# Two homes for h, and the lower halves of the turned tokens on GpSimd

### What is the reference?

```python
def tok(features, W1, b1, W2, b2, W3, b3):
    h = gelu(features @ W1 + b1)
    h = gelu(h @ W2 + b2)
    new_lens = sigmoid((h @ W3 + b3)[..., 0])
    new_lens = new_lens / sum(new_lens, axis=1) * (T / 2)
    return interp_weights(new_lens) @ features        # the warp: 750 -> 375 tokens

h = tok(x, ...)
h = h + attn(layernorm(h), ...)    # attn ends in an RMS norm
h = h + ffn(layernorm(h), ...)     # top-1 of 16 experts
```

### What was edited?

`h` gets two buffers that alternate by row, and `hres` with its copy is gone: `residual` reads the row's own home, and ScalarE's `take_h` waits for the residual of two rows back in place of the previous row's `xn` and copy. The subtraction that makes `xTl` for rows 1 to 7 moves from VectorE's list to GpSimd's, behind `norm3` and ahead of `counts` (for row 1 it is GpSimd's first call of the list); row 0's stays on VectorE. The lists, which were built from `step`, `opening` and `ending`, are now written out, the other calls in the order that they had.

```diff
-        h = sb("h", [TP, GJ, C])
-        hres = sb("hres", [TP, GJ, C])
+        h_homes = [sb(f"h_home{i}", [TP, GJ, C]) for i in range(2)]
...
+        def h_of(b):
+
+            return h_homes[b % 2]
...
 @block.gpsimd
+            def x_lo_next(m):
+
+                for i in range(2):
+                    after(pool, c_xth, m + 1, i + 1)
+                    after(pool, c_l1, m, 8)
+                    pool.tensor_tensor(xTl[:, i, 0:HALF], xTf[:, i, :], xTh[:, i, 0:HALF], ALU.subtract).then_inc(c_xtl.sem, 1)
...
+            x_lo_next(0)
+            differences(0, None)
+            sigmoid_pow(0, None)
+            differences(1, 0)
+            norm1(0, None)
+            x_lo_next(1)
+            sigmoid_pow(1, 0)
...
+            norm1(3, 2)
+            norm2(2, 1)
+            norm3(2, 1)
+            x_lo_next(4)
+            counts(2, 1)
...
 @block.scalar
             def take_h(b, prev):
                 after(act, c_warp, b, 1)
-                if prev is not None:
-                    after(act, c_xn, prev, 1)
-                    after(act, c_hres, prev, 1)
-                copy(h[:].rearrange("p j c -> p (j c)"), bank_warp(b)[0:TP, 0:GJ * C]).then_inc(c_h.sem, 1)
+                if b >= 2:
+                    after(act, c_h2, b - 2, 1)
+                copy(h_of(b)[:].rearrange("p j c -> p (j c)"), bank_warp(b)[0:TP, 0:GJ * C]).then_inc(c_h.sem, 1)
...
 @block.vector
-            def keep_h(b, prev):
-                after(dve, c_h, b, 1)
-                if prev is not None:
-                    after(dve, c_h2, prev, 1)
-                vec.tensor_copy(hres[:], h[:]).then_inc(c_hres.sem, 1)
...
-                    vec.bn_stats(st[:, j, :], h[:, j, :]).then_inc(c_bn.sem, 1)
+                    vec.bn_stats(st[:, j, :], h_of(b)[:, j, :]).then_inc(c_bn.sem, 1)
...
-                    last = vec.scalar_tensor_tensor(h2[:, j, :], o[:, j, :], rs2[:, 1, j:j + 1], hres[:, j, :], ALU.mult, ALU.add)
+                    last = vec.scalar_tensor_tensor(h2[:, j, :], o[:, j, :], rs2[:, 1, j:j + 1], h_of(b)[:, j, :], ALU.mult, ALU.add)
...
                 if f is not None:
                     query_max(f, before(f), 0)
-                if m is not None:
-                    x_lo_next(m)
                 if f is not None:
                     key_max(f, before(f), 0)
                     query_max(f, before(f), 1)
-                    keep_h(f, before(f))
```

More of the change, by code:

```diff
@@ new lines, in _ @@
+            x_lo_next(5)
+            counts(3, 2)
+            sigmoid_pow(5, 4)
+            scatter(3, 2)
+            differences(6, 5)
+            norm1(5, 4)
+            norm2(4, 3)
+            norm3(4, 3)
+            x_lo_next(6)
+            counts(4, 3)
+            sigmoid_pow(6, 5)
+            scatter(4, 3)
+            norm1(6, 5)
+            norm2(5, 4)
+            norm3(5, 4)
+            counts(5, 4)
+            differences(7, 6)
+            scatter(5, 4)
+            norm1(7, 6)
@@ L1028, in _ @@
             act.wait_ge(s_b1, 16)
-            pipeline(opening, step, ending)
+            gelu1(0, None, 0, 0)
+            gelu1(0, None, 0, 1)
+            h1_upper_first(0)
+            gelu1(0, None, 0, 2)
+            gelu1(0, None, 0, 3)
+            h1_upper_first(1)
+            gelu1(0, None, 1, 0)
+            gelu1(0, None, 1, 1)
+            gelu1(0, None, 1, 2)
+            x_hi_next(0)
+            gelu1(0, None, 1, 3)
+            gelu1(1, 0, 0, 0)
+            h1_upper(0, None, 1)
@@ new lines, in _ @@
+            gelu2(0, 0)
+            gelu2(0, 1)
+            gelu1(1, 0, 0, 1)
+            gelu1(1, 0, 0, 2)
+            gelu1(1, 0, 0, 3)
+            gelu2(0, 2)
+            h1_upper(1, 0, 0)
+            gelu2(0, 3)
+            gelu2(0, 4)
+            gelu2(0, 5)
+            gelu1(1, 0, 1, 0)
+            gelu2(1, 0)
+            gelu1(1, 0, 1, 1)
+            gelu1(1, 0, 1, 2)
+            gelu1(1, 0, 1, 3)
+            x_hi_next(1)
+            h1_upper(1, 0, 1)
+            take_h(0, None)
@@ new lines, in _ @@
+            take_qt(0, None, 1)
+            take_qt(0, None, 2)
+            h1_upper(2, 1, 1)
+            gelu2(2, 0)
+            take_h(1, 0)
+            xn_hi(1, 0)
+            memory_keys(1, 0)
+            gelu2(2, 1)
+            x_hi_next(2)
+            take_v(1, 0, 0)
+            take_v(1, 0, 1)
+            take_v(1, 0, 2)
+            take_xft(0, None)
+            query_exp(1, 0)
+            memory_keys(1, 1)
+            gelu2(2, 2)
+            memory_keys(1, 2)
+            gelu2(2, 3)
@@ new lines, in _ @@
+            key_exp(1, 0, 0)
+            memory_keys(1, 3)
+            query_exp(1, 1)
+            query_exp(1, 2)
+            route_exp(0, None)
+            key_exp(1, 0, 1)
+            key_exp(1, 0, 2)
+            key_exp(1, 0, 3)
+            gelu2(2, 4)
+            gelu1(3, 2, 0, 0)
+            gelu2(2, 5)
+            gelu1(3, 2, 0, 1)
+            take_kt(1, 0, 0)
+            gelu1(3, 2, 0, 2)
+            take_kt(1, 0, 1)
+            take_kt(1, 0, 2)
+            gelu1(3, 2, 0, 3)
@@ new lines, in _ @@
+            gelu1(3, 2, 1, 0)
+            h1_upper(3, 2, 0)
+            take_ctx(1, 0)
+            gelu1(3, 2, 1, 1)
+            gelu1(3, 2, 1, 2)
+            take_qt(1, 0, 0)
+            gelu1(3, 2, 1, 3)
+            take_qt(1, 0, 1)
+            take_qt(1, 0, 2)
+            h1_upper(3, 2, 1)
+            gelu2(3, 0)
+            take_h(2, 1)
+            xn_hi(2, 1)
+            memory_keys(2, 0)
+            gelu2(3, 1)
+            x_hi_next(3)
+            take_v(2, 1, 0)
+            take_v(2, 1, 1)
@@ new lines, in _ @@
+            take_v(2, 1, 2)
+            take_xft(1, 0)
+            query_exp(2, 0)
+            memory_keys(2, 1)
+            gelu2(3, 2)
+            memory_keys(2, 2)
+            gelu2(3, 3)
+            key_exp(2, 1, 0)
+            memory_keys(2, 3)
+            query_exp(2, 1)
+            query_exp(2, 2)
+            route_exp(1, 0)
+            key_exp(2, 1, 1)
+            key_exp(2, 1, 2)
+            key_exp(2, 1, 3)
+            gelu2(3, 4)
+            gelu1(4, 3, 0, 0)
+            gelu2(3, 5)
@@ new lines, in _ @@
+            take_h(3, 2)
+            xn_hi(3, 2)
+            memory_keys(3, 0)
+            gelu2(4, 1)
+            x_hi_next(4)
+            take_v(3, 2, 0)
+            take_v(3, 2, 1)
+            take_v(3, 2, 2)
+            take_xft(2, 1)
+            query_exp(3, 0)
+            memory_keys(3, 1)
+            gelu2(4, 2)
+            memory_keys(3, 2)
+            gelu2(4, 3)
+            key_exp(3, 2, 0)
+            memory_keys(3, 3)
+            query_exp(3, 1)
+            query_exp(3, 2)
@@ new lines, in _ @@
+            route_exp(2, 1)
+            key_exp(3, 2, 1)
+            key_exp(3, 2, 2)
+            key_exp(3, 2, 3)
+            gelu2(4, 4)
+            gelu1(5, 4, 0, 0)
+            gelu2(4, 5)
+            gelu1(5, 4, 0, 1)
+            take_kt(3, 2, 0)
+            gelu1(5, 4, 0, 2)
+            take_kt(3, 2, 1)
+            take_kt(3, 2, 2)
+            gelu1(5, 4, 0, 3)
+            gelu1(5, 4, 1, 0)
+            h1_upper(5, 4, 0)
+            take_ctx(3, 2)
+            gelu1(5, 4, 1, 1)
@@ new lines, in _ @@
+            gelu1(5, 4, 1, 2)
+            take_qt(3, 2, 0)
+            gelu1(5, 4, 1, 3)
+            take_qt(3, 2, 1)
+            take_qt(3, 2, 2)
+            h1_upper(5, 4, 1)
+            gelu2(5, 0)
+            take_h(4, 3)
+            xn_hi(4, 3)
+            memory_keys(4, 0)
+            gelu2(5, 1)
+            x_hi_next(5)
+            take_v(4, 3, 0)
+            take_v(4, 3, 1)
+            take_v(4, 3, 2)
+            take_xft(3, 2)
+            query_exp(4, 0)
+            memory_keys(4, 1)
@@ new lines, in _ @@
+            gelu2(5, 2)
+            memory_keys(4, 2)
+            gelu2(5, 3)
+            key_exp(4, 3, 0)
+            memory_keys(4, 3)
+            query_exp(4, 1)
+            query_exp(4, 2)
+            route_exp(3, 2)
+            key_exp(4, 3, 1)
+            key_exp(4, 3, 2)
+            key_exp(4, 3, 3)
+            gelu2(5, 4)
+            gelu1(6, 5, 0, 0)
+            gelu2(5, 5)
+            gelu1(6, 5, 0, 1)
+            take_kt(4, 3, 0)
+            gelu1(6, 5, 0, 2)
+            take_kt(4, 3, 1)
@@ new lines, in _ @@
+            take_kt(4, 3, 2)
+            gelu1(6, 5, 0, 3)
+            gelu1(6, 5, 1, 0)
+            h1_upper(6, 5, 0)
+            take_ctx(4, 3)
+            gelu1(6, 5, 1, 1)
+            gelu1(6, 5, 1, 2)
+            take_qt(4, 3, 0)
+            gelu1(6, 5, 1, 3)
+            take_qt(4, 3, 1)
+            take_qt(4, 3, 2)
+            h1_upper(6, 5, 1)
+            gelu2(6, 0)
+            take_h(5, 4)
+            xn_hi(5, 4)
+            memory_keys(5, 0)
+            gelu2(6, 1)
+            x_hi_next(6)
@@ new lines, in _ @@
+            take_v(5, 4, 0)
+            take_v(5, 4, 1)
+            take_v(5, 4, 2)
+            take_xft(4, 3)
+            query_exp(5, 0)
```

(573 more changed lines are left out.)

1154 lines of the change are left out of this document (374 added, 780 removed).

### What did one profiled run look like?

One profiled execution on the slowest core, in us unless ns is written; L12 is line 12 of the kernel. 1 busy time (PEld: TensorE's weight loads), 2 busy tenths in 40 slices (PEclk: granted clock), 3 DMA queues, 4 the chain that ended last, 5 costly groups with the idle time before them and its releaser, 6 DMA issues. The chain is left out here.

```text
span 392.4 us, 7891 instructions
## 1 busy us (share of the span) xinstructions
PE 374.4 (95%) x2702; PEld 327.1 (83%) x2702; DVE 335.1 (85%) x916; ACT 227.2 (58%) x433; POOL 111.8 (28%) x136
## 2 busy tenths in 40 slices
PE   8999899999999999999999999999999989999892
PEld 8887788888889888888988888888887788998892
DVE  4687869969897999799988999899998975888896
ACT  4653369627971699159933994389537743782200
POOL 6121301031152216221522141403330501107880
PEclk9999999999999999999999999999999999999998
DMA  7768002002000110002000200100000070331134
GB/s 222 193 197 272 2 1 85 3 0 82 5 20 3 27 62 22 3 0 85 14 10 1 86 7 15 47 0 3 22 0 0 22 195 7 89 118 33 41 80 126
DMA packets 16406, 21.58 MB, mean 55 GB/s; under 512 B 4930, under 2 KB 11928, under 8 KB 15934
## 3 DMA queue, kind: packets, MB, share of 16 engines
q1 hardware_dynamic: 12398, 18.30, 16.1%
q0 software_dynamic: 2880, 2.35, 2.4%
q10 hardware_dynamic: 1088, 0.42, 0.4%
HBM read 14.40 MB, written 6.62 MB: 54 GB/s over the span
## 5 line engine op out<-in xcount | busy, mean ns | idle before, releaser
L1093 PE MATMUL psB<-W2h,h1l 128*125 128x512 f32 x184 | 74.6, 406 | 0.0
L1094 PE MATMUL psB<-W2l,h1h 128*125 128x512 f32 x184 | 72.5, 394 | 0.0
L1095 PE MATMUL psB<-W2h,h1h 128*125 128x512 f32 x184 | 72.5, 394 | 0.0
L668 ACT ACTIVATE h2b<-h2b 125x512 f32<-125x512 f32 x48 | 30.0, 628 | 30.9 <-DVE h2b L1640 30.5
L1095 PEld LDWEIGHTS psB<-W2h,h1h 128*125 128x125 f32 x184 | 34.1, 185 | 8.5
L1094 PEld LDWEIGHTS psB<-W2l,h1h 128*125 128x125 f32 x184 | 34.2, 186 | 6.9
L1093 PEld LDWEIGHTS psB<-W2h,h1l 128*125 128x125 f32 x184 | 34.2, 186 | 6.9
L1640 DVE TENSOR_TENSOR h2b<-psB,b2r 125x512 f32<-125x512 f32 x48 | 32.8, 685 | 4.5 <-PE psB L1095 4.4
L651 ACT ACTIVATE h<-psA,b1c 128x376 f32<-128x376 f32 x60 | 33.3, 579 | 5.7 <-PE psA L1040 3.9
L1647 DVE CUSTOM_DVE_ANT_0 h2b<-h2b,W3r 125x512 f32<-125x512 f32 x48 | 32.9, 690 | 1.6 <-ACT h2b L668 1.4
L531 POOL TENSOR_TENSOR dx<-xt 125x640 f32<-125x640 f32 x8 | 12.9, 1617 | 64.6 <-PE psC L1118 53.0
(11 more groups left out here) (284 smaller groups left out, 970.0 us busy)
## 6 DMA issues: line engine op xcount, KB each, us to landing
xTf<-in_x_t SPq DMA_DIRECT2D x16, 187.5 KB, 2.5
xt<-in_x SPq DMA_DIRECT2D x8, 336.0 KB
slot_x<-eb_parts SPq DMA_DIRECT2D x2, 960.0 KB, 11.9
basef<-in_L_tok_W SPq DMA_DIRECT2D x4, 256.0 KB, 5.3
ewT<-in_expert_t SPq DMA_DIRECT2D x1, 1024.0 KB, 8.0
ewf<-slot_x SPq DMA_DIRECT2D x2, 480.0 KB, 6.2
h2b<-slot_x SPq DMA_DIRECT2D x2, 480.0 KB, 8.2
slot_y<-h SPq DMA_DIRECT2D x4, 240.0 KB, 2.4
```

Of the source, the lines that this page charges most:

```text
L668: nc.scalar.activation(slot, slot, ACT.Gelu).then_inc(c_g2.sem, 1)
L1093: mm(ps, lo, W2h[:, k, :], start=k == 0, stop=False)
L1094: mm(ps, hi, W2l[:, k, :], start=False, stop=False)
L1095: last = mm(ps, hi, W2h[:, k, :], start=False, stop=k == HK - 1)
```

### How fast was the old version?

| | |
|---|---|
| median of 3 runs | 393.8 us (lowest 393.59) |
| span of the profiled execution | 392.4 us |
| TensorE matmul busy | 374.4 us (95%), 2702 instructions |
| VectorE busy | 335.1 us (85%), 916 instructions |
| ScalarE busy | 227.2 us (58%), 433 instructions |
| GpSimd busy | 111.8 us (28%), 136 instructions |
| granted TensorE clock, mean | 0.996 of full speed |

### What was predicted before the run?

The prediction took TensorE to bound the middle, so VectorE's savings there counted zero and the opening was close to even; only the last rows paid: 393.8 - 0.7 = 393.1 us, range 391.0 to 394.8.

### What happened to the run time?

New time over old: 1.0083, so slower.

The changed kernel takes 397.55 us (median), the kernel before 394.33 us in the same comparison: a ratio of 1.0083 with a 95% interval of 1.0062 to 1.0104, so about 3.2 us slower. The forecast was 393.1 us, between 391.0 and 394.8. Each median is over six executions, one of them far out (2108 us before, 951 us after); without these two the medians are 397.43 us after and 394.03 before, and the ratio leaves them out.

A forecast was written before the change was run, and what follows sets the result against it.

The forecast's parts named there:

- TensorE sets the pace in the middle: Between 140 and 180 us: TensorE busy 39.72 of 40.00 us, so at most 0.28 us in 40 can come back.
- Each moved subtraction takes GpSimd 0.90 us: Fourteen subtractions on GpSimd: 0.90 us each, scaled from 1.54 us for 640 columns to 375, 12.6 us in all.
- The middle rows come out at zero: Middle rows: what VectorE saves becomes waiting for TensorE's last products, so the change there was put at zero.
- The opening is close to even: Opening: GpSimd's first subtraction would end near 16.3, TensorE takes it at 16.48; VectorE may begin its bias addition earlier.
- The last rows pay 0.7 us: From 260 to 300 us and behind: removing two residual copies (rows 6 and 7) saves 2 x 0.35 = 0.7 us.
- The second home of h gives ScalarE no wait: ScalarE, at h's two buffers: no added wait, since the residual two rows back is long done.
- the strongest way to slower: Seven rows, on the path: GpSimd's work stretches a VectorE pass by 0.77 us each, adding 5.4 us, about 399 us.

### Why was the prediction wrong: one engine's passes were priced as if the other stood still?

**The cause.** The kernel became 0.83% slower (397.55 against 394.33 us) because GpSimd's new subtractions start together with VectorE's pass that writes xf, the tokens normalized for the experts (in the opening xn, those for the attention), and VectorE's pass is held until GpSimd's has ended: two of its three parts grow from 345 to about 950 and 885 ns. When GpSimd was made to wait for that pass, and all else stayed as changed, the kernel took 393.52 us, a ratio to the kernel before of 1.000 (0.999 to 1.001).

- *TensorE sets the pace in the middle, and what VectorE is spared there becomes waiting.* This held. With the collision removed VectorE is rid of 10.4 us of work, and the kernel is no faster (393.52 us). With the two homes alone it took 393.78 us against 393.62.
- *Each moved subtraction takes GpSimd 0.90 us.* This held: 0.84 to 1.00 us each.
- *The middle rows come out at zero.* This step failed. The sum kept every remaining duration as the profile of before had it, and asked only whether work left VectorE or came to GpSimd. VectorE got 7.0 us back in stretched passes (xf 12.7 us in place of 6.9, xn 8.1 in place of 6.9), and TensorE, which transposes xf as soon as it is there, was held up by 0.21 to 0.34 us in each of five rows. With GpSimd made to wait in the opening alone, so that only these rows collide, the kernel took 395.06 us, 1.4 us more than the kernel before (ratio 1.0035).
- *The opening is close to even.* This step failed too, and it was the dearer one. For the first subtraction it held: GpSimd ended it at 15.84, and TensorE took it at 16.07 without a wait. But the prediction looked at row 1's subtraction only. Row 2's stands behind the GpSimd pass that releases xn (`norm1`) and collides with xn of row 0, where TensorE already waited 1.66 us. That wait grew to 2.83 us, and in some executions the granted clock was at half for 3.4 us near its end, about 1.5 us more. With GpSimd made to wait in the middle rows alone, so that only this collision was left, the kernel took 396.29 us, 2.6 us more than the kernel before (ratio 1.0064).
- *The last rows pay 0.7 us.* This step failed too: nothing came. VectorE's busy time between 260 and 300 us fell from 37.79 to 37.41 us (37.37 with the homes alone), TensorE's went from 38.71 to 38.73. The copy that lay in this stretch was that of row 5, at 260.19; the two that were counted, of rows 6 and 7, stood behind it, at 300.41 and 338.02. TensorE, 2.05 us behind the kernel before at 259 us, was still 2.06 behind at its last matmul. A high busy share did not make the removed copies part of the path.
- *The second home of h gives ScalarE no wait.* This held as far as the time shows: with the homes alone the kernel lost nothing.
- *As the strongest way to slower, GpSimd's work stretches a VectorE pass by 0.77 us in each of seven rows, about 399 us.* This was the right mechanism, with the wrong rows and the wrong price: it hit xf in five rows and xn in one; of 1.15 us of stretch per middle row only about 0.25 reached TensorE, and the opening cost more than any middle row. It stood as a side case beside a sum that did not contain it.

**What could have been read beforehand.** The profile of before has two groups that write a 125x3 tile with the same kind of pass, and one has a mean half as long again as the other (name, form, count, then busy us and mean ns):

```profile
L1708 DVE TENSOR_SCALAR rs<-mv 125x3 f32<-125x3 f32 x8 | 2.0, 248 | 0.3
L1814 DVE TENSOR_SCALAR rs<-mv 125x3 f32<-125x3 f32 x8 | 1.4, 169 | 0.3
```

The first group's mean comes from two long ones, 471 and 499 ns beside 170 of the others, and the timeline tells why: both run under GpSimd's dx (differences of tokens for the warp) and end when it does (here at 121.94 + 1.54 = 123.48 and 123.01 + 0.50 = 123.51).

```profile
121.94 1.54 POOL L531 TENSOR_TENSOR dx<-xt 125x640 f32<-125x640 f32 x1 [7.94 <-PE psC L1118]
...
123.01 0.50 DVE L1708 TENSOR_SCALAR rs<-mv 125x3 f32<-125x3 f32 x1
```

The Trainium skill, page "SBUF — State Buffer", section "Who interferes with whom", says the same as a rule: VectorE and GpSimd share a pair of SBUF ports by an exclusive lock that is held for the whole instruction; copies and scalar passes from SBUF to SBUF can need it, passes with two SBUF inputs need it against GpSimd's reads, reductions do not. The traces agree for GpSimd's wide passes: xf, xn and rs waited to the end of a GpSimd pass of 375 or 640 columns, one of h1's lower halves, with two SBUF inputs, took 2485 ns instead of 1719 beside dx, and the reductions and the passes that read PSUM kept 0.55 and 0.69 us beside the moved subtractions. For a narrow GpSimd pass they do not agree. Before the change the three parts of xn of row 6 ran wholly inside GpSimd's 125x3 pass on rs and took their usual 340, 341 and 341 ns, so that pass did not hold VectorE for its whole length:

```profile
288.89 1.19 POOL L553 TENSOR_TENSOR rs<-rs,m_half 125x3 f32<-125x3 f32 x1 [0.54 <-DVE rs L1789]
289.19 0.85 DVE L1719 TENSOR_SCALAR xn<-h,mv,rs 125x128 f32<-125x128 f32 x3
```

**What stays open.** Why the clock fell behind the longer wait in some executions and not in others was not settled. The profiled execution of the change waited 2.83 us and kept the full clock; that of the kernel with the subtractions moved but one home for h waited 2.83 us and lost it. Among the four profiles with the long wait, the clock had first risen to full at 6.34 us in the one that kept it and at 3.92, 4.27 and 5.73 us in the three that lost it; no run varied this. That the longer wait brings the fall is thus seen in three profiles and not shown as a cause. The prices of the two collisions, 1.4 and 2.6 us, add to 4.0 us; the changed kernel was measured at 3.2 us over the kernel before, that with the subtractions moved alone at 3.9.

### What carries over to other kernels?

Before giving GpSimd elementwise work to relieve VectorE, look at what VectorE does in the very moment when it will run: a call placed right behind the GpSimd result that releases a VectorE pass started with that pass here and held it, in each of five rows. A wait that lets VectorE's pass go first cost nothing here and took the whole loss away. And where TensorE was busy 39.7 of 40 us, relief for VectorE was worth nothing, while a delay of what TensorE transposes next was paid as soon as its slack was used up, 0.25 of 1.15 us per row.

### What did the runs show of the hardware?

- A held VectorE pass does not run at a part of its speed; it ends with GpSimd's pass: 950 ns against a GpSimd pass of 0.99 us that began 0.12 us earlier, and 333 ns for the third part once GpSimd was done. Even a pass on three columns took 499 instead of 170 ns and ended 0.03 us behind GpSimd's.
- It goes the other way too: GpSimd's dx of 128 columns, which takes 0.46 us, took 1.94 us (from 20.02, before the change) beside a lower half of h1 on VectorE that had begun at 19.15 and ended at 21.64.
- The effect needs no shared data: GpSimd passes over a constant into an unread buffer did the same (xf 0.86 to 1.79 us), and the kernel was 1.63% slower.
- With a TensorE wait of 2.7 to 2.9 us in the opening, three of the four profiled kernels that had it show 3.41 us at half clock (1.2 instead of 2.4 GHz), which began between 0.5 us ahead of the wait's end and 1.3 us behind it; the four profiles with 1.7 us at that place show none. TensorE's busy time did not show this (4.00 of 4.00 us); the clock column did (0.57).
